# A nested seven-product scheme for four of the seven products of L1, in three of four passes

### What is the reference?

```python
def ffn(x, k0, k1, k2, s0, s1, s2):            # k: random bits, a weight is +1 or -1
    h = jnp.concatenate([x, -x], axis=-1)       # 2048 features
    h = jax.nn.relu(s0 * _conn_dense(k0, h)) * 2     # L0: to 4096
    h = jax.nn.relu(s1 * _conn_dense(k1, h)) * 2     # L1: 4096 to 4096
    return s2 * _conn_dense(k2, h)                   # L2: to 1024

x = x + 0.5 * ffn(_layernorm(x))
x = x + causal_linear_attention(_layernorm(x))       # 16 heads of 64
x = x + 0.5 * ffn(_layernorm(x))
```

### What does the change do?

In passes 2 to 4 L1 goes by pairs of groups (512 output features). Products P1, P6, P5 and P7 of both groups are taken as two larger products, and each of these is computed again by seven products of half size: activations of 256 tokens, 8 matmuls for each side of 128 output features, with both sides in the two halves of one PSUM bank. P2, P4 and P3 stay as they are. A pair then has 20 chunks of weights of 256 KB instead of 14, and all eight PSUM banks form a ring. The inner differences of the activations are made by VectorE at the end of each L0 block (t_of, four more operations) and lie in SBUF where hid lay; the output of L1 therefore goes to DRAM (hid_d) after each pair and comes back, four loads of 14/16 of a block, at the end of L1. The weights of the inner products T1 to T4 are made by GpSimd in pass 1: 32 items of four tensor operations, 24 of them during L1, two in each of twelve groups, and 8 during L2. Beside this, hid of eight groups instead of six is spilled in pass 1, and the normalisation ahead of pass 4 moves from L0 of pass 3 to its L2. Passes 2 to 4 keep no other work of L1.

The core of the diff:

```diff
+SUB = ("p1", "p6", "p5", "p7", "p2", "p4", "p3")
+STEPS = 20
+M1 = STEPS * NP_
-SPILL = 6
+SPILL = 8
+NITEMS = 4 * NP_
+LATE = 24
...
# TensorE
+            def l1_pair(hp, gp, w, n):
+                ops = ((R11, T2), (T3, T1))[w]
...
+                X, Y, Z = (RING[(n + d) % 8] for d in range(3))
+                for s, sub in enumerate(SUB):
+                    r = STEPS * gp + (K_A, K_B)[w] + s
+                    out = banks8[{0: X, 4: X, 1: Y, 3: Y, 5: Y, 2: Z, 6: Z}[s]]
+                    e.wait_ge(w_in[slot(hp, r)], 16 * n_w(hp, r))
...
+                    for side, o in enumerate(ops):
+                        src = {"p1": act[:, o, 0:8, 0:256], "p5": act[:, o, 0:8, 256:512],
+                               "p2": act[:, o, 8:16, 0:256], "p3": act[:, o, 8:16, 256:512],
+                               "p7": ex[:, o - R11, 0], "p6": ex[:, o - R11, 1],
+                               "p4": ex[:, o - R11, 2]}[sub]
+                        for c in range(8):
+                            m = e.matmul(out[:, side * 256:side * 256 + 256],
+                                         wl1[:, slot(hp, r), 8 * side + c, :], src[:, c, :],
+                                         start=(s < 3 and side == 0 and c == 0), stop=(c == 7),
+                                         skip_group_check=True)
+                    m.then_inc(mmp, 1)
+
+            def l1_pairs(hp):
+                for gp in range(NP_):
+                    n = 12 * gp
+                    l1_product(hp, gp, 0, "P2", n)
+                    l1_product(hp, gp, 1, "P2", n + 1)
+                    l1_pair(hp, gp, 0, n + 2)
+                    l1_pair(hp, gp, 1, n + 5)
+                    l1_product(hp, gp, K_P4, "P4", n + 8)
...
# VectorE, t_of: also, in passes 2 to 4
+                e.tensor_tensor(out=t3, in0=b22, in1=b12, op=ALU.subtract).then_inc(tdn, 1)
+                e.wait_ge(tdn, n + 5)
+                e.tensor_tensor(out=b12, in0=b12, in1=b11, op=ALU.subtract).then_inc(tdn, 1)
...
# GpSimd
+            def item_ops(n, ks):
+                k, bufs, nth = item_set(n)
+                a11, a12, a21, a22 = bufs[0][:, 0], bufs[0][:, 1], bufs[1][:, 0], bufs[1][:, 1]
+                for op in ks:
+                    if op == 0:
+                        e.wait_ge(b_in[k], 32 * (nth + 1))
+                        e.tensor_tensor(out=a22, in0=a21, in1=a22, op=ALU.add,
+                                        saturate=False).then_inc(b_op, 1)
...
+            def keep_item(n):
...
+                e.wait_ge(b_op, 4 * n + 4)
+                for half in range(2):
+                    e.dma_start(out=k1e_d[2 * gp + pair, 4 + 2 * half:6 + 2 * half, :,
+                                          1024 * side:1024 * side + 1024]
+                                .rearrange("s p n -> p s n"), in_=bufs[half][:]
+                                ).then_inc(b_kept[k], 16)
+
+            def store_hid(hp, gp, q):
+                e.wait_ge(m1a, n_m1a(hp, gp, {A11: "r11", A22: "r22", A12: "r12", A21: "r21"}[q]))
+                e.dma_start(out=hid_d[q][:, gp * 1024:gp * 1024 + 1024], in_=hst[:, q, :]
+                            ).then_inc(hst_st[q], 16)
+
+            def load_hid(hp, q):
+                e.wait_ge(mmp, m1(hp, NP_ - 1, K_B - 1 if q in (A11, A12) else K_P4 - 1))
+                e.wait_ge(hst_st[q], 16 * 7 * hp)
+                e.dma_start(out=hidn[q][:, 0:14, :],
+                            in_=hid_d[q][:, 0:7168].rearrange("p (g n) -> p g n", n=512)
+                            ).then_inc(hid_in[q], 16)
...
# GpSimd, L1 of pass 1, group g
+                        n = 2 * (g - 3)
+                        some = 0 <= n < LATE
...
                             for i in (0, 2):
                                 keep(g + 1, i)
+                        if some:
+                            item_ops(n, range(2))
...
+                        if some:
+                            item_ops(n, range(2, 4))
+                            keep_item(n)
```

More of the change, by code:

```diff
@@ L49, with l1_chunks, chunks, before_pass @@
 NG = 16
+NP_ = NG // 2
 N1, N2 = 7 * NG, 7 * 4
-NP = N1 + N2
-NCH = 7 * NG + 7 * 4
+SUB = ("p1", "p6", "p5", "p7", "p2", "p4", "p3")
+SUB_ROW = {"p1": 0, "p2": 1, "p4": 3, "p6": 4, "p3": 5, "p7": 6, "p5": 7}
+STEPS = 20
+M1 = STEPS * NP_
+K_A, K_B, K_P4, K_P3 = 2, 9, 16, 18
+RING = (7, 5, 6, 0, 1, 2, 3, 4)
+NCH = N1 + N2
+def l1_chunks(hp):
+    return M1 if hp else N1
+def chunks(hp):
+    return l1_chunks(hp) + N2
+def before_pass(hp):
+    return sum(chunks(h) for h in range(hp))
 def p1(hp, g, i):
-    return NP * hp + 7 * g + i + 1
+    return before_pass(hp) + 7 * g + i + 1
+def m1(hp, gp, k):
+    return before_pass(hp) + STEPS * gp + k + 1
 def p2(hp, i, j):
-    return NP * hp + N1 + 4 * i + j + 1
+    return before_pass(hp) + l1_chunks(hp) + 4 * i + j + 1
 def slot(hp, r):
-    return (NCH * hp + r) % 8
+    return (before_pass(hp) + r) % 8
 def l2_done(hp):
-    return NP * (hp + 1)
+    return before_pass(hp + 1)
 def chunk(ap, gc):
@@ L106 @@
 KB = 1024
-R11, R21, R22, T1, T2, T3, T4 = range(7)
+R21, R22, R11, T1, T2, T3, T4 = range(7)
 A11, A12, A21, A22 = range(4)
@@ L235, in build_program @@
     tdn, l1d, l2d, sdn = S("tdn"), S("l1d"), S("l2d"), S("sdn")
+    m1d, m1a = S("m1d"), S("m1a")
+    hst_st = [S(f"hst_st{q}") for q in range(4)]
+    hid_in = [S("hid_in0"), S("hid_in1")] + 2 * [S("hid_in23")]
+    b_in = [S(f"b_in{k}") for k in range(4)]
+    b_op = S("b_op")
+    b_kept = [S(f"b_kept{k}") for k in range(4)]
     u8_in = [S(f"u8_in{b}") for b in range(2)]
@@ L244, in build_program @@
     k2_in, k2_a, k2_dv, k2_kept = S("k2_in"), S("k2_a"), S("k2_dv"), S("k2_kept")
-    spilled = [S(f"spilled{j}") for j in range(SPILL)]
+    spilled = [S(f"spilled{j}") for j in range(2)]
     refilled = S("refilled")
@@ L277, in build_program, with n_l1a, n_l1d, n_m1d @@
         + [w + str(j) for w in ("c21", "c22", "c12") for j in range(4)])}
[L279 to L283, removed]
+    def n_l1a(g, what):
+        return 5 * g + L1A[what]
+    def n_l1d(g, what):
+        return 5 * g + L1D[what]
+    M1D = {n: k + 1 for k, n in enumerate(
+        ["u2A", "u3A", "q22A", "q21A", "q12A", "U2", "c11a", "c11b",
+         "u2B", "u3B", "q22B", "q21B", "q12B", "U3", "V", "C22",
+         "c21a", "c21b", "c12a", "c12b"])}
+    M1A = {n: k + 1 for k, n in enumerate(
+        ["eA", "q11A", "eB", "r11", "q11B", "r22", "r12", "r21"])}
+    def n_m1d(hp, gp, what):
+        return 20 * (NP_ * (hp - 1) + gp) + M1D[what]
+    def n_m1a(hp, gp, what):
+        return 8 * (NP_ * (hp - 1) + gp) + M1A[what]
+    def n_tdn(hp, nb, k):
+        return (64 * hp - 32 + 8 * nb if hp else 4 * nb) + k
+    def wait_l1_end(e, hp, a_or_d):
+        if a_or_d == "a":
+            e.wait_ge(*((m1a, n_m1a(hp, NP_ - 1, "r21")) if hp else (l1a, n_l1a(NG - 1, "r12"))))
+        else:
+            e.wait_ge(*((m1d, n_m1d(hp, NP_ - 1, "c12b")) if hp else (l1d, n_l1d(NG - 1, "c12"))))
+    BANK_READ = ("c11a", "c11b", "q11A", "q21A", "q12A", "q11B", "q21B", "q12B",
+                 "c21a", "c21b", "c12a", "c12b")
+    def item_set(n):
+        if n < LATE:
+            return n % 3, bset[n % 3], n // 3
+        k = n % 4
+        return k, blate[k], (n - LATE) // 4 + (LATE // 3 if k < 3 else 0)
+    def last_ring(b):
+        return max(n for n in range(12 * NP_) if RING[n % 8] == b)
+    def wait_bank_read(e, hp, n):
+        gp, what = n // 12, BANK_READ[n % 12]
+        if what in M1A:
+            e.wait_ge(m1a, n_m1a(hp, gp, what))
+        else:
+            e.wait_ge(m1d, n_m1d(hp, gp, what))
     def n_l2d(hp, what):
@@ L298, in n_w @@
     def n_w(hp, r):
-        return sum(1 for h in range(hp + 1) for c in range(0 if h else N1, NCH)
+        return sum(1 for h in range(hp + 1) for c in range(0 if h else N1, chunks(h))
                    if slot(h, c) == slot(hp, r) and (h, c) <= (hp, r))
@@ L326, in wait_x2 @@
     def wait_x2(e, t):
[L328 removed]
+        e.wait_ge(x2_st[t % 8], 16 * (t // 8 + 1))
     def n_out(hp):
@@ L413, in load_d0, with load_item @@
                         e.wait_ge(d_kept[q3], 16 * len(range(q3, 8, 3)))
-                e.dma_start(out=d0w[:, q, :, :], in_=d0_d[nb]).then_inc(d_in[q], 16)
+                if hp == 1 and nb == 2:
+                    e.wait_ge(b_kept[2], 32 * len(range(2, LATE, 3)))
+                if hp == 3 and nb < 3:
+                    e.wait_ge(applied, 24)
+                e.dma_start(out=d0v[:, q, :, :], in_=d0_d[nb]).then_inc(d_in[q], 16)
+            def load_item(n):
+                gp, i = item_of(n)
+                pair, side = SIDE[i]
+                if n == 0:
+                    e.wait_ge(applied, 16)
+                    for q in range(3):
+                        e.wait_ge(d_kept[q], 16 * len(range(q, 8, 3)))
+                for half in range(2):
+                    r = 7 * (2 * gp + half) + i
+                    e.wait_ge(w_kept[r % 8], 16 * (r // 8 + 1))
+                k, bufs, nth = item_set(n)
```

(115 more changed lines are left out.)

532 lines of the change are left out of this document (381 added, 151 removed).

### Where does the old version spend its time?

One profiled execution on the slowest core, in us unless ns is written; L12 is line 12 of the kernel. 1 busy time (PEld: TensorE's weight loads), 2 busy tenths in 40 slices (PEclk: granted clock), 3 DMA queues, 4 the chain that ended last, 5 costly groups with the idle time before them and its releaser, 6 DMA issues.

```text
span 2716.7 us, 35429 instructions; the slowest of 8 cores (2707.7 to 2716.7 us)
## 1 busy us (share of the span) xinstructions
PE 2652.3 (98%) x12880; PEld 1201.8 (44%) x12880; DVE 960.9 (35%) x1235; ACT 691.8 (25%) x1139; POOL 175.2 (6%) x303
## 2 busy tenths in 40 slices
PE   5999999999999999998999899999999999999998
PEld 2444444444444444443444344444444444444443
DVE  6665666451211111345886331111133111111142
ACT  3454444302411111103555341111110331111110
POOL 0022222200000000001000000000000000000000
PEclk9999999999999999999999899999999999999999
DMA  6555545454033333464532532222235202222242
GB/s 190 163 186 171 180 142 172 140 161 148 24 94 98 100 93 99 117 212 125 125 82 60 163 82 76 76 78 77 75 116 187 70 28 76 76 78 76 76 128 109
DMA packets 174776, 307.50 MB, mean 113 GB/s; under 512 B 73232, under 2 KB 73232, under 8 KB 173840
## 3 DMA queue, kind: packets, MB, share of 16 engines
q1 hardware_dynamic: 141504, 175.71, 23.8%
q0 software_dynamic: 32672, 127.95, 14.0%
q10 hardware_dynamic: 432, 1.57, 0.2%
HBM read 229.68 MB, written 77.59 MB: 113 GB/s over the span
## 4 chain that ended last, share of the span: by engine, by line
PE 95%; DMA 2%; issue 1%; DVE 1%; ACT 0%; SPq 0%; POOL 0%; DVEq 0%; ACTq 0%; POOLq 0%
PE ps L776 57%; PE ps L735 16%; PE ps L824 14%; PE ps L853 8%; DMA u<-k 1%; DMA wl<-k2c_scr 1%; PE ps L868 0%; PE ps L847 0%; DMA xst<-x_scr 0%; PE ps L886 0%; DVE d0w L1186 0%; ACT xnf L1136 0%; DMA qtr<-qn 0%; PE ps L696 0%; ACT wl L946 0%
## 5 line engine op out<-in xcount | busy, mean ns | idle before, releaser
L776 PE MATMUL ps<-act,wl 128*128 128x512 f16 x7168 | 1548.3, 379 | 1.2 <-DVE act L1211 1.2
L776 PEld LDWEIGHTS ps<-act,wl 128*128 128x128 fp8e4 x7168 | 701.1, 98 | 847.8 <-issue 3.0
L735 PE MATMUL ps<-xnf,d0w 128*128 128x512 f16 x2048 | 447.1, 381 | 8.6 <-DVE d0w L1186 6.9
L735 PEld LDWEIGHTS ps<-xnf,d0w 128*128 128x128 fp8e4 x2048 | 201.1, 98 | 253.7 <-issue 15.1
L974 ACT ACTIVATE act<-ps,deriv 128x512 f16<-128x512 f32 x256 | 174.1, 688 | 407.8 <-PE ps L735 407.8
L824 PE MATMUL ps<-wl,hid 128*128 128x512 fp8e4 x1024 | 222.6, 379 | 1.8 <-DMA wl<-k2c_scr 1.8
L1010 ACT ACTIVATE hid<-tmp,deriv 128x512 f16<-128x512 f32 x64 | 46.0, 718 | 559.9 <-DVE tmp L1302 559.9
L1291 DVE TENSOR_TENSOR tmp<-ps,tmp 128x512 f32<-128x512 f32 x64 | 44.3, 692 | 377.5 <-PE ps L776 374.5
L824 PE MATMUL ps<-wl,act 128*128 128x512 fp8e4 x768 | 167.1, 379 | 0.0
L1297 DVE TENSOR_TENSOR tmp<-ps,tmp 128x512 f32<-128x512 f32 x64 | 44.3, 692 | 321.8 <-PE ps L776 321.8
L824 PEld LDWEIGHTS ps<-wl,hid 128*128 128x128 f16 x1024 | 100.1, 98 | 123.0 <-issue 2.7
(11 more groups left out here) (125 smaller groups left out, 1529.0 us busy)
## 6 DMA issues: line engine op xcount, KB each, us to landing
wl<-k1c_scr SPq DMA_DIRECT2D x336, 256.0 KB, 2.6
k1c_scr<-wl POOLq DMA_DIRECT2D x112, 256.0 KB, 2.5
wl<-k2c_scr SPq DMA_DIRECT2D x112, 256.0 KB, 4.6
stg<-k SPq DMA_DIRECT2D x64, 256.0 KB, 5.7
d0w<-d_scr SPq DMA_DIRECT2D x24, 512.0 KB, 3.5
xh<-x_in POOLq DMA_DIRECT2D x18, 512.0 KB, 9.0
u<-k SPq DMA_DIRECT2D x16, 512.0 KB, 5.9
x_scr<-xh POOLq DMA_DIRECT2D x16, 512.0 KB, 3.8
```

Of the source, the lines that this page charges most:

```text
L735: i = e.matmul(bank[b], d0w[:, nb % 3, c, q * 128:(q + 1) * 128], xnf[:, c, th * 512:(th + 1) * 512], start=(c == 0), stop=(c == 7))
L776: m = e.matmul(bank[b], wl1[:, slot(hp, r), c, :], act[:, L1_B[p], c, :], start=(i < 3 and c == 0), stop=(c == 15), skip_group_check=True)
```

### What were the times without the change?

| | |
|---|---|
| time, median of 3 runs | 2718.51 us (2717.32 to 2719.79) |
| span of the profiled execution (slowest of 8 cores) | 2716.7 us (others from 2707.7) |
| TensorE busy | 2652.3 us, 98% |
| VectorE, ScalarE, GpSimd busy | 35%, 25%, 6% |
| moved to and from DRAM | 307.50 MB, mean 113 GB/s |

### What was predicted before the run?

TensorE was taken to bound the kernel, so removed columns are time. From 2718.5 us, minus 76 for nested products, plus 20 for GpSimd's excess in pass 1 and 8 for reload and seams: 2670.5, predicted 2671 us, range 2638 to 2745.

### What happened to the run time?

The kernel now needs 4.0% more time.

The kernel became slower. Its time over the time of before is 1.0405, with a 95% interval of 1.0371 to 1.0439; the profiled execution took 2829.33 us (span 2827.8 us), against 2718.51.

The account below looks back on a forecast made before the run.

Parts of the forecast that it names:

- The gain of the nested products: L1 of passes 2 to 4: 256-column matmuls at 109.4 ns, 45.2 us a pair instead of 48.4, 76 us less in all.
- The price of one operation of GpSimd: Pass 1: a two-input operation of 1,024 elements estimated at 2.2 us, where under 1.9 us would fit.
- What the excess costs in L1 of pass 1: GpSimd exceeds a group's 24.2 us by 2.4 us in twelve groups, partly absorbed by the eight-slot ring: 20 us added.
- The rival that I named: Pass 1: VectorE and GpSimd delay each other, operations 3.5 us, twelve groups 13 us longer each, about 2790 us; slower 0.16.
- The seams of passes 2 to 4: The hid reload ahead of L2 and the seams of three passes add 8 us.

### Why was the prediction wrong?

The prediction was 2671 us, 2638 to 2745; it was 2829, on the side that had a chance of 0.16. The main cause of the measured outcome is the 128 tensor operations that the change gives to GpSimd in pass 1. Without them L1 of pass 1 took 390.4 us instead of 467.4 (before: 388.2), its L2 120.2 instead of 148.6 (before: 96.7), and the kernel 2731 us.

- **The gain of the nested products: right in its price.** Predicted 76 us from 109.4 ns for a matmul of 256 columns, with the weight load hidden. Measured -63 us; with the reload of hid cut to a fourteenth, L1 took 361.4 us in each of the three passes, which is 25.5 less and 76.5 in all. That is 45.2 us for a pair, and with 216 ns for 96 of 512 columns (45.2 - 20.7) / 224 = 109 ns for one of 256. The missing 13 us are the end of L1, where the reload delays weights: in pass 2 TensorE waited 0.9 us for weights of L1 and 3.7 us for the first of L2.
- **The price of one operation of GpSimd: near.** I took 2.2 us where 1.9 would fit. Measured 2.0 at the least and 2.4 in the mean of the first 24 items, the sets of weights made during L1. The Trainium skill, "GPSIMD Engine Reference", section "3.1 Elementwise — side-by-side cycle accounting", gives 4497 ns for a two-input add of 2,048 elements in 32-bit floats, so half of it as an estimate for 1,024; the trace of these fp8 operations agrees.
- **What the excess costs in L1 of pass 1: the step that failed.** I counted GpSimd's busy time against 24.2 us a group, found 2.4 us too much and let the ring of eight weight slots absorb part of it: 20 us. GpSimd was indeed busy 261 of 300 us, or 26.8 us of a group that now takes 24.2 + 79.2 / 12 = 30.8; the excess of busy time is the one that I foresaw, the cost in L1 is 79 us, four times as large. What the sum left out is that the stores of built slots and of L2's weights are in the same queue, in order; only my rival had slots waiting for GpSimd's stores, at a longer operation. A store that is ready waits for operations of 2 to 4 us ahead of it, its slot or buffer comes free late, the next build comes late, and so does GpSimd's next store, which waits for that build: a ring of waits, read from the chain, in which GpSimd is 13% idle and TensorE 17%. What the runs show is the worth of the order: with these stores issued from SyncE's queue and the item loads from GpSimd's, and every operation kept, L1 fell from 467 to 419 us; with the item loads alone moved, it took 476. With tiny transfers in place of the operations, the same two moves took L1 from 484 to 414 us.
- **The rival that I named, the two engines delaying each other: seen, not needed for a loss of this size in L1, and perhaps a part of the loss in L2.** It had operations of 3.5 us, 13 us more for each of twelve groups, since the slots wait for GpSimd's stores, and about 2790 us (its own terms, 2718.5 - 76 + 8 + 12 x 13, give 2806.5). In this kernel the operations of L1 took 2.4 us in the mean and a group grew by 79.2 / 12 = 6.6 us. VectorE was busy 62% there with all its work, not with builds alone as I had it. Three of its four 512-element builds (weights of L2) went from 0.69 to 2.0 to 2.8 us, as the Trainium skill, "GPSIMD Engine Reference", section "1. Specifications", has it: GpSimd's SBUF interfaces are shared with VectorE, with contention for instructions with two SBUF inputs. But with tiny DRAM transfers in GpSimd's queue in place of the operations, which left the builds at 0.69 us, L1 took 484 us; these transfers also made the loads of bits land in 10.1 us instead of 5.6, so this run does not price the occupied queue by itself. With the stores and item loads moved, the same replacement took 5 us from L1, but 52 from L2 of pass 1 and 55 from the kernel (2799 to 2744). There GpSimd, 93% busy with operations of 2.7 us, issued the refill of hid 18 us after L2 had begun; with four transfers in 2.0 us for each operation it was 24 us ahead. An operation with no VectorE instruction beside it takes 2.0 us as well, which points to the stretching; but the replacement also took away the operations' waits for their loads, and no run separates the two.
- **L2 of pass 1: not in my sum, +52 us.** Eight items run there. Without the operations 28 us went away. In the kernel after, L2's weights stand in SyncE's queue behind item loads (TensorE waited 30.5 us at once), and the refill of hid behind GpSimd's operations (15.4 us). The chain through this stage is GpSimd's: four operations of one item took 24 us beside VectorE's differences of hid, three of which took 6.04 us each, and 4.43 in the kernel before; the other items' operations, a store and the weights follow:

```profile
623.67 15.70 DMA bl<-k1e_scr
639.51 5.72 POOL bl L707
645.37 6.01 POOL bl L711
651.51 6.01 POOL bl L715
657.65 6.01 POOL bl L719
...
705.41 5.93 DMA wl<-k2c_scr
```

With the item loads and stores moved and tiny transfers in place of the operations, the stage took 97.9 us, where it was 96.7 before; with the operations kept in that order it took 149.7.
- **The seams of passes 2 to 4: 8 us predicted, 44 measured.** Cutting the reload of hid brought 12 us in these stages, most of it in pass 2, and 13 at the end of L1. Nothing was gained in L2 of pass 3 (+13 us), whose chain shows the transposes for pass 4 ahead of L2's weights. In pass 2 the chain shows loads of x for attention, of 8.0 and 12.8 us. Neither was tried by itself.
- **What stays open.** With the stores and item loads moved, L1 of pass 1 still had 23 to 28 us more than without operations, with the builds stretched or not; late loads of L2's bits in that order stand in the chain and weren't taken away. What the stretching costs in the kernel after isn't shown.

The sum with what was measured: -63.4 + 79.2 + 51.9 + 43.7 - 0.3 = +111.1 us.

### What carries over to other kernels?

Work given to an engine with room must be counted in the order of its queue, not only in busy time: ask which transfers that queue issues, who waits for them, and what the longest operation ahead of them costs. Here GpSimd was 25% busy and seemed free, but every slot of the weight ring came free through its queue. And price its operation beside what VectorE does at that time: the same one took 2.0 us alone and up to 6.0. Before a large gain is put on a bounded engine, the seams are worth a row each as well: the nested products kept their price to a nanosecond, and nearly all that was lost lay in stages whose matmuls did not change.

### What did the runs show of the hardware?

- A transfer of 256 bytes, DRAM to DRAM, occupied GpSimd for 0.50 us; one of 256 KB for 0.55 to 0.77. So with a thousandth of the bytes it was occupied nearly two thirds as long or more, and 283 tiny ones took 137 of 300 us.
- GpSimd and VectorE stretch each other. Alone, a two-input operation of 1,024 fp8 elements on GpSimd took 2.0 us, beside builds up to 3.9, beside VectorE's differences of hid 6.0, and these 6.04 instead of 4.43. A 512-element build took 0.69 us alone and, three of the four, 2.0 to 2.8 in the mean beside such operations; one of 2,048 elements 2.28 and up to 2.84, so the short one was stretched by the larger factor.
- Where TensorE waited, its granted clock was lower too. In 630 to 730 us, where it was busy 60 of 100 us, it was 0.78; in pass 2, where it was busy 359 of 360, 1.00. L1 of pass 1 needed 406.8 us busy for 1,792 matmuls, 387.9 in the run that left the operations out, so 19 of the 79 us are slower matmuls. The longest single matmuls of 512 columns show 634 ns there, the usual ones 379 (the way through the pipe is part of both); I read them as the lower level, 1.2 GHz, and the full one of 2.4.
- Matmuls of 256 columns behind 128-column fp8 weight loads ran at 109 ns by the working above, half of 216: the loads were hidden.
